# Transposing the LoRA activations of an HGRN and MoE-LoRA kernel by VectorE and ScalarE instead of TensorE

## The chip, the cores and the metric

The kernel runs on one core of a Trainium2 chip. The metric is the device time of one execution in microseconds (us). Three runs of the kernel before took 526.72, 526.89 and 528.19 us; their median is 526.89 us.

## What is computed

Two sequences of 2048 tokens, width 512, go through a gated linear recurrence and then a linear layer with eight LoRA experts (rank 16), of which each token uses two:

```
x = x + attn(layernorm(x))
  i = silu(x Wi) * sigmoid(-(x Wf));  a = sigmoid(x Wf)
  o_t = a_t * o_(t-1) + i_t                       # scan over the tokens
  attn = (rms(o) * g_norm_weight * silu(x Wg)) Wo
x = x + ffn(layernorm(x))
  out = x W^T;  logits = x gate_w^T
  wmat = top-2 weights, softmax, normalised, * 16 # 0 for the other six experts
  h[t, e, r]  = sum_h x[t, h] A[e, r, h]
  hw[t, e, r] = h[t, e, r] * wmat[t, e]
  ffn = out + sum_{e, r} hw[t, e, r] B[e, o, r]
```

## The kernel before

The 4096 tokens are cut into eight blocks of 512 tokens, alternating between the two sequences. Each product is made in fp32r with every operand split into a high part (`_h`) and a remainder (`_l`), as three matmuls (lines 899, 900, 901 of `product`). The five engines have queues written out by hand; semaphores tie them together. A loop (`flow`) makes one step per block. A step runs the attention part of the block `now` and, in between, the expert part of the block before it, `prev`; it also prepares the first norm of the next block, `nxt`. The last block's expert part follows the loop as a tail.

In a step TensorE does this, in order: for each of the four feature chunks c = 0 to 3 the projections F, I and G of `now` (three times 12 matmuls of 512 columns, into `psum_f`, `psum_i`, `psum_g`); behind chunk 2 `expert_first(prev)`, the half of W that shares its columns with A and the gate, which gives h and the logits; behind chunk 3 `lora_transposes(prev)` (line 957), `expert_second(prev)` (979), one small matmul pair for the RMS sums (`rms_sums`, 993) and `attention_out(now, n)` for four token tiles n (1003).

`expert_second` makes, for each of the four token tiles n of 128, the remaining W columns 0 to 323 (`w_half`, 12 matmuls of 324 columns) and the LoRA product with B (`lora`, three matmuls per column range) in one PSUM bank (`bank_e2(n)`). LoRA needs the weighted activations hw with their 128 expert-rank columns on the partitions, so hw (128 tokens x 128, four tiles) has to be transposed to hwT. TensorE does it in `lora_transposes` into the bank `tp[0]`; ScalarE copies that to `hwT_h` (`hw_hi`, line 514) and VectorE takes the remainder into `hwT_l` (`hw_lo`, 718). `expert_second` does the W halves of tiles 0 and 1 first, then waits for `s_hwlo`, then LoRA of tiles 0 and 1 in two column ranges (324 and 188 columns, `w_then_lora`), then for tiles 2 and 3 LoRA in one range of 512 columns and the W half behind it. Each tile ends with `s_e2`.

VectorE around this place, for chunk 3: `silu_i` (650), `scan` (655, 660, 663), `hw_lo`, `gated` (667, 669, 674), `og_lo` (678), then `squares_transposed` (733) and `partial_sums` (738), which feed `rms_sums`; then, mixed, `norm1_centre` and `norm1_apply` of the next block (619, 625; two parts each), the four outputs `final(prev, n)` (727), `mean_square` (747) and `t1_lo` (634), and then `residual` of `now` (753) with norm 2. `attention_out(now, n)` overwrites a bank that a `final` reads, so it waits for (2, 3, 3, 4) of them. `final` of tiles 2 and 3 waits until the store of tile 0 or 1 has left `outb`.

ScalarE has in chunk 3 the sigmoids of F, I and G (438, 439, 443, 449), `hw_hi`, the square of o (459) and `og_hi` (465).

For the blocks 1 to 6 the kernel already makes the transpose of the second norm's output without TensorE: VectorE transposes 32x32 blocks in place (783), and ScalarE moves of 32 partitions x 256 elements (line 420, `x2_moves`, 32 a step) put the blocks where they belong. The tile `xn` that holds them is not read after chunk 1 until norm 2 of the same step.

## Time and profile before

| | |
|---|---|
| median of three runs | 526.89 us |
| the profiled execution | 526.38 us |
| its span, first to last instruction | 524.6 us |
| mean granted TensorE clock | 0.996 of full speed |
| TensorE matmuls busy | 515.6 us (98%) |
| VectorE busy | 416.8 us (79%) |
| ScalarE busy | 281.9 us (54%) |
| GpSimd busy | 56.0 us (11%) |

The time of a profiled execution is its span and the start and end around it. Busy shares are means over the whole span; what a wait is worth is read from the timeline of the place where it lies. Matmuls overlap, so the distance from one start to the next is what one of them costs, not its duration. The list of waits gives, for each waiting line, who released it, the total, how often, and the longest.

### The profile page before, as it was taken

The page shows a single profiled execution, that of the slowest core. Times are in us where ns is not written, and L with a number is a line of the kernel's source. Part 1 is how long each engine was busy: PE and PEld are TensorE (multiplying, and loading weights), DVE is VectorE, ACT ScalarE, POOL GpSimd, SP SyncE. Part 2 cuts the span into 40 slices and gives each one's busy share as a digit, 9 for nine tenths or more (in the row PEclk, how much of TensorE's full clock was granted, in tenths as well). Part 3 has the DMA queues.
Part 4 walks back from the last instruction along what each step waited for, and adds up shares of the span by engine and source line. Part 5 has one row for each costly group of instructions (what it writes and reads, how often), then busy time and mean ns, then how long its engine had stood idle before and what let it go on. Part 6 is the DMA issues. An engine that isn't in the chain of part 4 may idle for free.

```text
span 524.6 us, 7248 instructions
## 1 busy us (share of the span) xinstructions
PE 515.6 (98%) x2598; PEld 440.6 (84%) x2598; DVE 416.8 (79%) x795; ACT 281.9 (54%) x620; POOL 56.0 (11%) x71
## 2 busy tenths in 40 slices
PE   7999899999999999999999999999999999999997
PEld 7878688898898888988889988889888888898887
DVE  7779997699668987789758997689966898678573
ACT  5686235521996149941699207973199623973020
POOL 3030210012000120002100020000300012000110
PEclk9999899999999999999999999999999999999999
DMA  7821040011301231012400114002140110000202
GB/s 260 324 99 43 0 161 0 33 69 46 135 2 41 81 121 40 1 42 81 161 0 1 61 62 160 1 1 102 26 156 1 41 73 8 1 1 2 80 1 80
DMA packets 15796, 34.07 MB, mean 65 GB/s; under 512 B 1680, under 2 KB 1680, under 8 KB 15632
## 3 DMA queue, kind: packets, MB, share of 16 engines
q1 hardware_dynamic: 15760, 33.61, 17.6%
q8 instruction: 20, 0.33, 0.3%
q14 instruction: 16, 0.13, 0.1%
HBM read 25.18 MB, written 8.42 MB: 64 GB/s over the span
## 4 chain that ended last, share of the span: by engine, by line
PE 88%; DVE 6%; DMA 3%; ACT 1%; issue 1%; SPq 0%; DVEq 0%; ACTq 0%
PE psum_m L899 10%; PE psum_m L900 10%; PE psum_m L901 10%; PE psum_f L899 5%; PE psum_f L901 5%; PE psum_f L900 5%; PE psum_i L900 5%; PE psum_i L901 5%; PE psum_i L899 5%; PE psum_g L900 5%; PE psum_g L899 5%; PE psum_g L901 5%; PE psum_t L899 3%; PE psum_t L901 3%; PE psum_t L900 3%; DMA x_seq<-in_x 2%
## 5 line engine op out<-in xcount | busy, mean ns | idle before, releaser
L899 PE MATMUL psum_m<-wffn_h,x2T_h 128*128 128x324 f32 x188 | 59.2, 315 | 0.0
L438 ACT ACTIVATE decay<-psum_f 128x512 f32<-128x512 f32 x32 | 18.6, 583 | 74.4 <-PE psum_f L901 73.9
L900 PE MATMUL psum_m<-wffn_l,x2T_h 128*128 128x324 f32 x188 | 58.3, 310 | 0.0
L901 PE MATMUL psum_m<-wffn_h,x2T_l 128*128 128x324 f32 x188 | 58.2, 310 | 0.0
L899 PE MATMUL psum_f<-xnT_h,wproj_h 128*128 128x512 f32 (+1 forms) x132 | 52.4, 397 | 2.3 <-DVE xnT_l L634 2.2
L901 PE MATMUL psum_f<-xnT_h,wproj_l 128*128 128x512 f32 (+1 forms) x132 | 51.7, 392 | 0.0
L900 PE MATMUL psum_f<-xnT_l,wproj_h 128*128 128x512 f32 (+1 forms) x132 | 51.7, 391 | 0.0
L899 PE MATMUL psum_g<-xnT_h,wproj_h 128*128 128x512 f32 x128 | 50.7, 396 | 0.3 <-DVE gate L667 0.3
L899 PE MATMUL psum_i<-xnT_h,wproj_h 128*128 128x512 f32 x128 | 50.6, 396 | 0.0
L900 PE MATMUL psum_i<-xnT_l,wproj_h 128*128 128x512 f32 x128 | 50.6, 395 | 0.0
L900 PE MATMUL psum_g<-xnT_l,wproj_h 128*128 128x512 f32 x128 | 50.6, 395 | 0.0
L901 PE MATMUL psum_i<-xnT_h,wproj_l 128*128 128x512 f32 x128 | 50.6, 395 | 0.0
L901 PE MATMUL psum_g<-xnT_h,wproj_l 128*128 128x512 f32 x128 | 50.5, 395 | 0.0
L660 DVE TENSOR_TENSOR_SCAN o<-decay,carry,value 128x512 f32<-128x512 f32 x32 | 41.6, 1300 | 1.1
L408 ACT ACTIVATE xnT_h<-xT 128x1024 fp32r<-128x1024 f32 x14 | 14.9, 1063 | 50.7 <-DVE xT L625 50.7
L420 ACT ACTIVATE stats_bc<-xn 32x256 f32<-32x256 f32 x96 | 39.8, 414 | 2.2
L420 ACT ACTIVATE outb<-xn 32x256 f32<-32x256 f32 x96 | 39.8, 414 | 2.2
L899 PE MATMUL psum_m<-wo_h,ogT_h 128*128 128x512 f32 x96 | 38.6, 402 | 0.0
L901 PE MATMUL psum_m<-wo_h,ogT_l 128*128 128x512 f32 x96 | 37.9, 395 | 0.0
L900 PE MATMUL psum_m<-wo_l,ogT_h 128*128 128x512 f32 x96 | 37.9, 395 | 0.0
L650 DVE TENSOR_TENSOR value<-psum_i,value 128x512 f32<-128x512 f32 x32 | 22.1, 691 | 18.9 <-ACT value L443 18.9
L899 PEld LDWEIGHTS psum_m<-wffn_h,x2T_h 128*128 128x128 f32 x188 | 35.3, 188 | 0.8
(182 smaller groups left out, 1246.4 us busy)
## 6 DMA issues: line engine op xcount, KB each, us to landing
x_seq<-in_x SPq DMA_DIRECT2D x7, 1024.0 KB, 5.4
xT<-in_xT SPq DMA_DIRECT2D x7, 1024.0 KB, 7.6
out<-outb SPq DMA_DIRECT2D x28, 256.0 KB, 2.0
stats_bc<-stats_row SPq DMA_DIRECT2D x7, 512.0 KB, 3.5
x_seq<-in_x SPq DMA_DIRECT2D x4, 256.0 KB, 3.3
x<-in_wo SPq DMA_DIRECT2D x1, 1024.0 KB, 6.2
out<-x SPq DMA_DIRECT2D x4, 256.0 KB, 2.0
x<-in_wproj SPq DMA_DIRECT2D x3, 256.0 KB, 4.0
```

The lines of the kernel that those rows point to most:

```text
L408: nc.scalar.activation(chunks_of(xnT_h, k), chunks_of(xT, k), ACT.Copy).then_inc(s_t1hi, NK // 2)
L420: nc.scalar.activation(dst, src, ACT.Copy).then_inc(s_x2mv, 1)
L438: nc.scalar.activation(decay[:, :], bank[QF][:, :], ACT.Sigmoid).then_inc(s_decay, 1)
L650: nc.vector.tensor_tensor(value[:, :], bank[QI][:, :], value[:, :], ALU.mult).then_inc(s_u, 1)
L660: nc.vector.tensor_tensor_scan(o[:, :], decay[:, :], value[:, :], state, ALU.mult, ALU.add).then_inc(s_scan, 1)
L899: nc.tensor.matmul(dst, lh, rh, start=start and t == 0, stop=False)
L900: nc.tensor.matmul(dst, lh, rl, start=False, stop=False)
L901: last = nc.tensor.matmul(dst, ll, rh, start=False, stop=stop and t == len(terms) - 1)
```

## The change

For every block but the last, hw is transposed without TensorE:

- VectorE, right behind hw, transposes it by 32x32 blocks in one 128x512 instruction into `xn[:, 0]` (`hw_blocks`).
- ScalarE moves the sixteen groups of blocks (source quarter q, target quarter r) to `xn[:, 1]` (`hw_moved`), each 32 partitions x 128 elements: four before the sigmoid of G, four behind the square, eight behind `og_hi`. `hw_hi` follows them and reads `hw_moved` instead of PSUM.
- `hw_lo` on VectorE moves from behind the scan to behind `partial_sums`, and the order of the outputs and of the next block's norm 1 behind it changes.
- TensorE drops the four transposes in the loop. `expert_second` does all four W halves, then waits for `s_hwlo`, then all four LoRA products in two column ranges each.
- The last block keeps the old way.

On ScalarE, chunk 3 of a middle step, before (names are out<-in; `inject<-o` is the square of o):

```order
L438 ACTIVATE decay<-psum_f 128x512
L439 ACTIVATE inject<-psum_f 128x512
L443 ACTIVATE value<-psum_i 128x512
L449 ACTIVATE gate<-psum_g 128x512
L514 ACTIVATE hwT_h<-psum_t 128x512
L459 ACTIVATE inject<-o 128x512
L465 ACTIVATE ogT_h<-gate 128x512
L408 ACTIVATE xnT_h<-xT 128x1024 x2
```

and with the change:

```order
L441 ACTIVATE decay<-psum_f 128x512
L442 ACTIVATE inject<-psum_f 128x512
L446 ACTIVATE value<-psum_i 128x512
L522 ACTIVATE xn<-xn 32x4x32 x4
L452 ACTIVATE gate<-psum_g 128x512
L462 ACTIVATE inject<-o 128x512
L522 ACTIVATE xn<-xn 32x4x32 x4
L468 ACTIVATE ogT_h<-gate 128x512
L522 ACTIVATE xn<-xn 32x4x32 x8
L532 ACTIVATE hwT_h<-xn 128x512
L411 ACTIVATE xnT_h<-xT 128x1024 x2
```

The moves are the rows `xn<-xn`. `hwT_h` goes from ahead of the square to behind `og_hi` and the last eight moves.

On VectorE, from behind the scan of chunk 3 to the third output, before:

```order
L718 TENSOR_TENSOR hwT_l<-psum_t,hwT_h 128x512
L667 TENSOR_TENSOR gate<-psum_g,gate 128x512
L669 TENSOR_TENSOR gate<-o,gate 128x512
L674 TENSOR_TENSOR osum<-osum,inject 128x512
L678 TENSOR_TENSOR ogT_l<-gate,ogT_h 128x512
L733 STREAM_TRANSPOSE inject<-osum 128x512
L738 TENSOR_REDUCE osq_part<-inject 128x16
L619 TENSOR_TENSOR xT<-xT,stats_bc 128x1024
L727 TENSOR_TENSOR outb<-psum_m,x 128x512
L625 TENSOR_TENSOR xT<-xT,stats_bc 128x1024
L727 TENSOR_TENSOR outb<-psum_m,x 128x512
L619 TENSOR_TENSOR xT<-xT,stats_bc 128x1024
```

and with the change, from the last product of `gated` on:

```order
L697 TENSOR_TENSOR osum<-osum,inject 128x512
L701 TENSOR_TENSOR ogT_l<-gate,ogT_h 128x512
L760 STREAM_TRANSPOSE inject<-osum 128x512
L765 TENSOR_REDUCE osq_part<-inject 128x16
L745 TENSOR_TENSOR hwT_l<-xn,hwT_h 128x512
L642 TENSOR_TENSOR xT<-xT,stats_bc 128x1024
L648 TENSOR_TENSOR xT<-xT,stats_bc 128x1024
L754 TENSOR_TENSOR outb<-psum_m,x 128x512 x2
L642 TENSOR_TENSOR xT<-xT,stats_bc 128x1024
L754 TENSOR_TENSOR outb<-psum_m,x 128x512
L774 TENSOR_SCALAR ms<-psum_t 32x4 x4
L648 TENSOR_TENSOR xT<-xT,stats_bc 128x1024
```

`hwT_l` has moved from the front of the first piece to behind `osq_part`; the first output now stands behind centre and apply of part 0, with centre of part 1 behind the second.

The whole diff:

```diff
--- before.py
+++ after.py
@@ -200,6 +200,7 @@
         s_oT, s_part = sem("osum_transposed"), sem("osq_part_ready")
         s_t1lo, s_t2lo, s_hwlo = sem("t1_lo"), sem("t2_lo"), sem("hw_lo")
         s_x1w, s_top, s_topi, s_gap = sem("x1_rest"), sem("top_ready"), sem("topi_ready"), sem("gap_ready")
+        s_hwsq, s_hwmv = sem("hw_squares_transposed"), sem("hw_squares_moved")
         s_eq, s_pick, s_wmat, s_hw = sem("eq_ready"), sem("pick_ready"), sem("wmat_ready"), sem("hw_ready")
         s_ob, s_ms, s_x1 = sem("out_ready"), sem("ms_ready"), sem("x1_ready")
         s_bn1, s_mv1, s_ve1, s_xn1 = sem("bn1_done"), sem("mv1_done"), sem("ve1_ready"), sem("xn1_ready")
@@ -233,6 +234,8 @@
             if is_block(b, 1):
                 return h[:, :, :].rearrange("p n e -> p (n e)")[:, 0:D]
             return stats_bc[:, n % 2 * 2:n % 2 * 2 + 2, :, :].rearrange("p n s t -> p (n s t)")
+
+        hw_blocks, hw_moved = xn[:, 0, :], xn[:, 1, :]
 
         def out_tile(b, n):
 
@@ -509,9 +512,24 @@
                 nc.scalar.activation(topw[:, :, 0], gap[:, :], ACT.Sigmoid).then_inc(s_topw, 1)
                 nc.scalar.activation(topw[:, :, 1], gap[:, :], ACT.Sigmoid, scale=-1.0).then_inc(s_topw, 1)
 
+            def hw_moves(b, columns):
+
+                act.wait_ge(s_hwsq, b.j + 1)
+                for r in columns:
+                    for q in range(NSQ):
+                        src = hw_blocks[q * SQ:(q + 1) * SQ].rearrange("p (n r t) -> p n r t", r=NSQ, t=SQ)[:, :, r]
+                        dst = hw_moved[r * SQ:(r + 1) * SQ].rearrange("p (n q t) -> p n q t", q=NSQ, t=SQ)[:, :, q]
+                        nc.scalar.activation(dst, src, ACT.Copy).then_inc(s_hwmv, 1)
+
             def hw_hi(b):
-                act.wait_ge(s_hwt, b.j + 1)
-                nc.scalar.activation(hwT_h[:, :], tp[0][:, :], ACT.Copy).then_inc(s_hwhi, 1)
+                if b is LAST:
+                    act.wait_ge(s_hwt, 1)
+                    src = tp[0][:, :]
+                else:
+                    act.wait_ge(s_hwmv, NSQ * NSQ * (b.j + 1))
+                    act.wait_ge(s_e2, NT * b.j)
+                    src = hw_moved
+                nc.scalar.activation(hwT_h[:, :], src, ACT.Copy).then_inc(s_hwhi, 1)
 
 
             act.wait_ge(s_const, 2)
@@ -543,14 +561,14 @@
                         scale_wo((0, 1))
                     if prev is None and c == 2:
                         split_weights(G_FFN3)
+                    if prev is not None and c == 3:
+                        hw_moves(prev, (0,))
                     output_gate(now, c)
                     if prev is None and c == 1:
                         scale_wo((2, 3))
                     if prev is None and c == 3:
                         split_weights(G_FFN2)
                         split_weights(G_B)
-                    if prev is not None and c == 3:
-                        hw_hi(prev)
                     if moves and c == 1:
                         x2_moves(prev, c, (2, 3))
                     if is_block(prev, 0) and c == 1:
@@ -561,12 +579,17 @@
                     elif c == 2 and nxt is not None:
                         norm1_sums(prev, nxt)
                     square(now, c)
+                    if prev is not None and c == 3:
+                        hw_moves(prev, (1,))
                     if c == 0 and prev is None:
                         norm1_sums(prev, nxt)
                     if is_block(prev, 0) and c == 0:
                         t2_hi(prev, 0)
                         t2_hi(prev, 1)
                     og_hi(now, c)
+                    if prev is not None and c == 3:
+                        hw_moves(prev, (2, 3))
+                        hw_hi(prev)
                     if moves and c < 2:
                         x2_hi(prev, c)
                     if prev is not None and c == 2:
@@ -712,10 +735,14 @@
                                         h[:, :, 0:ER].rearrange("p n (e r) -> p n e r", r=R),
                                         wmat[:, :, :].unsqueeze(3).broadcast_to([P, NT, E, R]),
                                         ALU.mult).then_inc(s_hw, 1)
+                if b is not LAST:
+                    dve.wait_ge(s_hw, b.j + 1)
+                    nc.vector.transpose(hw_blocks, hw[:, :, :].rearrange("p n e -> p (n e)")).then_inc(s_hwsq, 1)
 
             def hw_lo(b):
                 dve.wait_ge(s_hwhi, b.j + 1)
-                nc.vector.tensor_tensor(hwT_l[:, :], tp[0][:, :], hwT_h[:, :].bitcast(F32),
+                src = tp[0][:, :] if b is LAST else hw_moved
+                nc.vector.tensor_tensor(hwT_l[:, :], src, hwT_h[:, :].bitcast(F32),
                                         ALU.subtract).then_inc(s_hwlo, 1)
 
             def final(b, n, src):
@@ -827,8 +854,6 @@
                         norm2_apply(prev, 2)
                         norm2_apply(prev, 3)
                     scan(now, c)
-                    if prev is not None and c == 3:
-                        hw_lo(prev)
                     if is_block(prev, 0) and c == 1:
                         t2_lo(prev, 2)
                         t2_lo(prev, 3)
@@ -854,23 +879,33 @@
                     if c == 2 and nxt is not None:
                         norm1_send(nxt)
                 squares_transposed(now)
-                if prev is not None:
+                if prev is None:
+                    norm1_centre(nxt, 0)
                     partial_sums(now)
-                for n in range(NT):
-                    if nxt is not None and n % 2 == 0:
-                        norm1_centre(nxt, n // 2)
-                    if prev is None and n == 0:
-                        partial_sums(now)
-                    if prev is not None:
-                        final(prev, n, bank_e2(n))
-                    if nxt is not None and n % 2 == 0:
-                        norm1_apply(nxt, n // 2)
-                    if n == 2:
-                        mean_square(now)
-                        if nxt is not None:
-                            t1_lo(nxt, 0)
-                if nxt is not None:
+                    norm1_apply(nxt, 0)
+                    norm1_centre(nxt, 1)
+                    norm1_apply(nxt, 1)
+                    mean_square(now)
+                    t1_lo(nxt, 0)
                     t1_lo(nxt, 1)
+                else:
+                    partial_sums(now)
+                    hw_lo(prev)
+                    if nxt is not None:
+                        norm1_centre(nxt, 0)
+                        norm1_apply(nxt, 0)
+                    final(prev, 0, bank_e2(0))
+                    final(prev, 1, bank_e2(1))
+                    if nxt is not None:
+                        norm1_centre(nxt, 1)
+                    final(prev, 2, bank_e2(2))
+                    mean_square(now)
+                    if nxt is not None:
+                        norm1_apply(nxt, 1)
+                    final(prev, 3, bank_e2(3))
+                    if nxt is not None:
+                        t1_lo(nxt, 0)
+                        t1_lo(nxt, 1)
                 residual(now, 0)
                 for n in range(1, NT):
                     residual(now, n)
@@ -882,8 +917,6 @@
                     for i in range(2):
                         dve.wait_ge(s_out[i], (prev.j + 1) * (NT // 2 * 16))
                     norm2_apply(now, NT - 1)
-                if prev is not None:
-                    dve.wait_ge(s_hwt, prev.j + 1)
 
             flow(step)
             expert_inputs(LAST)
@@ -978,17 +1011,13 @@
 
             def expert_second(b):
 
-
-                for n in range(2):
-                    pe.wait_ge(s_x1w, NT * b.j + n + 2)
+                for n in range(NT):
+                    if n != 2:
+                        pe.wait_ge(s_x1w, NT * b.j + (2, 3, 0, 4)[n])
                     w_half(bank_e2(n), n, True)
                 pe.wait_ge(s_hwlo, b.j + 1)
-                for n in range(2):
+                for n in range(NT):
                     w_then_lora(bank_e2(n), n)
-                for n in range(2, NT):
-
-                    lora(bank_e2(n), n, slice(0, D), True, False)
-                    w_half(bank_e2(n), n, False).then_inc(s_e2, 1)
 
             def rms_sums(b):
 
@@ -1051,7 +1080,6 @@
                 projection(now, 3, QI)
                 projection(now, 3, QG)
                 if prev is not None:
-                    lora_transposes(prev)
                     expert_second(prev)
                 if prev is None:
                     first_attention_out(now)
```

## Rows read from the trace of the kernel before

**Rows 1.** the page, part 1 (busy us) and part 4 (chain that ended last).

```profile
PE 515.6 (98%) x2598; PEld 440.6 (84%) x2598; DVE 416.8 (79%) x795; ACT 281.9 (54%) x620; POOL 56.0 (11%) x71
...
PE 88%; DVE 6%; DMA 3%; ACT 1%; issue 1%; SPq 0%; DVEq 0%; ACTq 0%
```

**Rows 2.** waits of TensorE: waiting line <- releaser: total us, times, longest.

```profile
PE psum_f L899 <- DVE xnT_l L634: 2.2, 1, 2.2
```

**Rows 3.** timeline (start us, us, what), TensorE, 228 to 240 us.

```profile
228.74 0.60 PE L960 MATMUL psum_t<-ident,hw 128*128 128x128 f32 x4
...
229.32 0.31 PE L900 MATMUL psum_m<-wffn_l,x2T_h 128*128 128x324 f32 x1
...
232.72 0.31 PE L899 MATMUL psum_m<-wb_h,hwT_h 128*128 128x324 f32 x1
...
233.47 0.34 PE L899 MATMUL psum_m<-wb_h,hwT_h 128*128 128x324 f32 x1
...
234.26 0.42 PE L899 MATMUL psum_m<-wb_h,hwT_h 128*128 128x512 f32 x1
...
239.25 0.29 PE L1000 MATMUL psum_t<-osq_part,quads 128*128 128x16 f32 x2
239.38 0.47 PE L899 MATMUL psum_m<-wo_h,ogT_h 128*128 128x512 f32 x1
```

**Rows 4.** the same view, VectorE, 225 to 238 us.

```profile
225.41 0.69 DVE L711 TENSOR_TENSOR hw<-h,wmat 128x512 f32<-128x512 f32 x1
...
226.77 0.69 DVE L650 TENSOR_TENSOR value<-psum_i,value 128x512 f32<-128x512 f32 x1 [0.55 <-ACT value L443]
...
228.22 1.28 DVE L660 TENSOR_TENSOR_SCAN o<-decay,carry,value 128x512 f32<-128x512 f32 x1
...
233.37 0.70 DVE L733 STREAM_TRANSPOSE inject<-osum 128x512 f32<-128x512 f32 x1
...
234.72 1.22 DVE L619 TENSOR_TENSOR xT<-xT,stats_bc 128x1024 f32<-128x1024 f32 x1
235.85 0.68 DVE L727 TENSOR_TENSOR outb<-psum_m,x 128x512 f32<-128x512 f32 x1
...
237.59 0.68 DVE L727 TENSOR_TENSOR outb<-psum_m,x 128x512 f32<-128x512 f32 x1
```

**Rows 5.** the same view, ScalarE, 226 to 230 us.

```profile
226.14 0.60 ACT L443 ACTIVATE value<-psum_i 128x512 f32<-128x512 f32 x1 [0.36 <-PE psum_i L901]
228.94 0.60 ACT L449 ACTIVATE gate<-psum_g 128x512 f32<-128x512 f32 x1 [2.20 <-PE psum_g L901]
...
229.91 0.64 ACT L459 ACTIVATE inject<-o 128x512 f32<-128x512 f32 x1
```

**Rows 6.** page, part 5: out<-in xcount, busy, mean ns; the wide moves.

```profile
L420 ACT ACTIVATE outb<-xn 32x256 f32<-32x256 f32 x96 | 39.8, 414 | 2.2
```

**Rows 7.** timeline, ScalarE, 192 to 222 us.

```profile
192.09 3.49 ACT L420 ACTIVATE stats_bc<-xn 32x256 f32<-32x256 f32 x8
195.60 0.60 ACT L443 ACTIVATE value<-psum_i 128x512 f32<-128x512 f32 x1
...
220.79 0.61 ACT L505 ACTIVATE h<-psum_m 128x136 f32<-128x136 f32 x3
221.28 0.29 ACT L505 ACTIVATE h<-psum_t 128x136 f32<-128x136 f32 x1
```

**Rows 8.** timeline, VectorE, 503 us (last step).

```profile
503.51 0.54 DVE L779 TENSOR_SCALAR xn<-x,mv,rstd 128x512 f32<-128x512 f32 x1
```

**Rows 9.** timeline, TensorE, 504 us.

```profile
504.19 0.63 PE L910 MATMUL psum_g<-ident,xn 128*128 128x128 f32 x4 [0.40 <-DVE xn L779]
```

**Rows 10.** page, part 6: DMA issues, count, KB, us to landing.

```profile
out<-outb SPq DMA_DIRECT2D x28, 256.0 KB, 2.0
```

**Rows 11.** timeline, VectorE, first chunk of a step, 196 us.

```profile
196.30 0.69 DVE L650 TENSOR_TENSOR value<-psum_i,value 128x512 f32<-128x512 f32 x1 [1.41 <-ACT value L443]
```

**Rows 12.** stretch: PE, PEld, DVE, ACT, POOL busy, granted clock, DMA.

```profile
60.00:63.00 3.00, 3.00 (x8) 2.32 (x8) 2.80 (x6) 0.00 (x0) 0.67 (x2) 0.52 0.00 0
```

## The prediction

> **What bounds the kernel now.** I read the page's busy shares first: TensorE is busy 98% of the span and the chain of work that ended last lies on it for 88% [rows 1]. Then the list of TensorE's waits: its longest is 2.2 us near the start, before block 1's projections, and nothing in the six alike steps that follow holds it [rows 2]. So time falls only where TensorE's own instructions go, and rises wherever the change makes it wait. Last I read the timelines of TensorE, ScalarE and VectorE in one middle step (about 214 to 251 us); the same place comes again every 62.6 us. All working below uses that step's clock, and a price per step is multiplied at the end. The change acts in seven steps, those whose previous block is 0 to 6.
>
> **TensorE's own instructions.** From the start of the four hw transposes to the second matmul of the first W half are 0.58 us (228.74 to 229.32) [rows 3]. Two W halves have 24 matmuls; the 23 from 229.32 to 232.72 took 3.40 us, so 0.148 us each. Without the transposes the second W matmul comes 0.148 us after the start: 0.43 us are saved. Against this, tiles 2 and 3 now do LoRA in two column ranges, six matmuls, where three of 512 columns stood. The split form took 0.75 us for tile 0 and 0.79 for tile 1 (232.72, 233.47, 234.26) [rows 3]. Four of them are 0.75 + 3 x 0.79 = 3.12 us. Before, all LoRA products took 239.25 - 232.72 less two W halves (3.55) = 2.98 us. So 0.14 us are added, and 0.29 us per step is the net gain if TensorE waits for nothing new: 7 x 0.29 = 2.0 us. That is the whole possible gain, since the four W halves (48 x 0.148 = 7.10 us) only change their place. TensorE would reach the first LoRA product at 228.74 + 7.10 = 235.84 and attention_out(0) at 235.84 + 3.12 + 0.13 (the rms matmul, 239.25 to 239.38 [rows 3]) = 239.09, where it was 239.38.
>
> **When is hwT_l ready?** Before, it hung on one copy from PSUM behind the transposes. Now it hangs on 16 small ScalarE moves.
> VectorE: hw ends at 225.41 + 0.69 = 226.10; the added 128x512 transpose, priced by the same instruction on osum at 233.37, 0.70 us [rows 4], ends at 226.83. Most of it falls in the 0.55 us in which VectorE had waited for value [rows 4]; I put 0.10 us of delay on the scan, so it ends at 228.22 + 1.28 + 0.10 = 229.60.
> ScalarE: the first four moves lie between value (until 226.74) and gate (from 228.94, after a wait of 2.20 us) [rows 5] and are hidden; that cover would hold up to 2.1 us. The other twelve are not. Square follows the scan: 229.63 to 230.27 (0.64 us, as at 229.91 [rows 5]); four moves; og_hi; eight moves; the split into hwT_h; and VectorE's hwT_l.
> What one move costs is the number that decides. The trace has no 32x128 move; it has two groups of 96 moves of 32x256 between the same kinds of tiles. One takes 0.414 us [rows 6], and eight in a row 3.51 us from start to the next instruction (192.09 to 195.60) [rows 7]: 0.439 us each, so each begins after the one ahead has ended, plus 0.025. By length, 0.64 us for 512 elements and 0.414 for 256 make 0.88 ns an element, so 128 elements take about 0.30 us and **a move about 0.33 us**. The bounds are far apart. From above, 0.44 us, the wide move's own. From below, 0.165 us, the pitch of the 128x136 copies of h, which do overlap (220.79 to 221.28 for three) [rows 7]. I take 0.33, because the wide moves are the nearest row: 32 partitions, a group of partitions that changes from one to the next (there the target, here the source), same function.
> So: four moves from 230.29 to 231.61 (og is ready by then: its two products of 0.69 us follow gate's end at 229.54 and the scan, to near 231.1); og_hi 0.64 to 232.25; eight moves 2.64 to 234.90; hwT_h 0.64 to 235.55; hwT_l starts 235.58 and ends 236.27 (0.69, as for hw [rows 4]). From VectorE to a waiting TensorE are 0.14 us: xn ended 503.51 + 0.54 = 504.05 [rows 8], the matmul began 504.19 [rows 9]. TensorE starts LoRA at **236.4 instead of 235.84**: a new wait of 0.56 us.
>
> **What is late next.** VectorE sits behind hw_lo with everything else. It now stands after partial_sums, and both products with the statistics' first half come before the first output. hw_lo 235.58; centre 236.19; apply waits for centre's end (1.22), 237.44; final(0) one pitch later (1.13 us, 234.72 to 235.85 [rows 4]) at 238.57; final(1) at 239.18 (0.61: 237.59 - 235.85 - 1.13), until 239.87. attention_out(0) writes the bank that final(1) reads, so it starts at 239.87 + 0.14 = **240.0**. From the wait for hwT_l alone it would be 236.4 + 3.12 + 0.13 = 239.65. Before, final(1) was over at 238.27 and nobody waited. Per middle step 240.0 - 239.38 = **+0.6 us**. In the seventh step there is no next block's centre and apply, so only the first wait counts: 239.65 - 239.38 = +0.27 us.
> Further down VectorE is late but covered. final(2) waits until tile 0's store has landed (2.0 us from issue [rows 10]): 239.26 + 2.0 gives about 241.4 where the queue is free at 240.9, so another 0.5 us. attention_out(1) needs final(2) by 242.8, and has it by 242.1. I count 1.9 us of lateness at residual(0). It falls into the 1.41 us that VectorE waits before the next step's first chunk [rows 11] plus the 0.6 us by which TensorE is later too: 2.0 us of cover, just enough. norm1_send stands behind the new transpose, so SyncE stores and broadcasts the statistics 0.7 us later; centre, which reads them, comes 1.5 us later (236.2 for 234.72), and that covers it.
> The Trainium skill, page "VectorE: DVE Perf Modes", section "Rules for kernel authors", advises TensorE for a 128x128 transpose whose result may go to PSUM; by it this change goes the dearer way. The rows bear it out here: 0.43 us of TensorE for all four transposes.
>
> **The sum.** Six steps x 0.6 + 0.27 = +3.9 us. The profiled execution took 526.38 us (span 524.6), so 530.3; the median shown is 526.89, 0.5 above it, so I put the forecast at **530.8 us**, 0.7% slower.
>
> **The rivals.**
> 1. *The moves overlap* (faster). At 0.165 to 0.25 us a move the twelve exposed ones take 2.0 to 3.0 us instead of 4.0; hwT_l is ready before 235.84 and final(1) before 239.0; the whole gain stays: 526.89 - 2.0 = 524.9. For it speak the h copies [rows 7]; against it the eight wide moves in 3.51 us. The point from which it decides is 0.256 us a move; at 0.28 the step breaks even. Chance 0.15.
> The Trainium skill, page "ScalarE: Activation LUTs", section "What ACT_TABLE_LOAD costs", gives 186 ns plus 0.833 ns an element and an overlap of about 93 ns between neighbours. An estimate by that page is 0.20 us a move, which is this rival; for the 256-wide move it would be 0.31 us where the trace has 0.44, so the trace does not follow its overlap here.
> 2. *In between*: a move of 0.26 to 0.30 us, or a fixed cost of mine that is 0.4 us too high; gain and waits cancel, 526 to 528. Chance 0.12.
> 3. *The waits bring the clock down.* After the 2.2 us wait [rows 2] the stretch from 60 to 63 us had a granted clock of 0.52 [rows 12], that is its lower level of 1.2 GHz, so about half of 3 us was lost, 1.5 us. Six times that on top is 540. Against it: behind the 0.40 us wait at 504.19 [rows 9] four transposes took 0.63 us, against 0.60 with no wait [rows 3]. Chance 0.05.
> 4. *VectorE's lateness runs into the next step*: the cover of 2.0 us against 1.9 is thin. If ScalarE's wide x2 moves or the first chunk then start 0.3 us later and that reaches TensorE, 6 x 0.3 adds 1.8: about 532.6. The first projection that waits for that chunk is I of chunk 1, four projections into the step, which speaks against. Chance 0.07.
>
> **How the numbers follow.** My forecast's own case, a move of 0.31 to 0.36 us (per step +0.36 to +0.96), covers 529 to 533; chance 0.61. This kernel's measurement can tell about 0.3% (1.6 us) from no change. Faster by more is rival 1, 0.15; within it is rival 2, 0.12; slower is the forecast with rivals 3 and 4, 0.73. The range leaves out the most of rival 1 and rival 3: 525.6 to 534. The bound of 0.44 us a move would give 6 x 1.9 + 1.6 = 13 us more, 540, outside it, as the length of a move is surely in its price.
>
> **What the profile of the changed kernel would show.** TensorE's waits should name hwT_l with about 0.5 us seven times and outb's final with about 0.3 us six times. The moves of xn should take 0.30 us each and eight of them 2.6 to 2.7 us. Four LoRA pairs should take 3.1 us. If eight moves take under 2.1 us and TensorE still has no waits, rival 1 is right. If the granted clock falls to 1.2 GHz behind the new waits, rival 3; if VectorE's wait before a step's first chunk is gone and ScalarE's x2 moves start late, rival 4. I would be wrong altogether if some other reader of the banks or of xn holds the engines first.

## The result, and the profile after

The changed kernel took 531.0 us (median of four runs, 530.22 to 532.03) where the kernel before took 527.03 (526.72 to 528.19) beside it: a ratio of 1.010 with a 95% interval of 1.0079 to 1.0121. Timed again later, in five rounds, it took 530.05 against 526.64 us, 1.0073 (1.0057 to 1.0088). It is slower by 3.4 to 4.0 us. The profiled execution took 530.22 us, its span 528.4 (before 524.6).

The page of the changed kernel, parts 1 and 4, against [rows 1]:

```profile
PE 514.9 (97%) x2612; PEld 440.2 (83%) x2612; DVE 420.9 (80%) x802; ACT 318.3 (60%) x732; POOL 56.0 (11%) x71
...
ACT 34%; PE 28%; DVE 24%; issue 9%; DMA 4%; SPq 1%; DVEq 0%; ACTq 0%
```

TensorE has lost 0.7 us of work and the span is 3.8 us longer. The chain of work that ended last lay on TensorE for 88%; now it lies on ScalarE for 34%, on VectorE for 24% and on TensorE for 28%. TensorE is still busy for 97%: its share of busy time alone would not show this.

Its waits (total us, times, longest), against [rows 2]:

```profile
PE psum_m L932 <- DVE hwT_l L745: 3.1, 7, 0.7
PE psum_f L932 <- DVE xnT_l L657: 2.2, 1, 2.2
...
PE psum_m L932 <- DVE outb L754: 1.0, 6, 0.2
```

The wait near the start is the old one. The one for `hwT_l` comes seven times, the one for the outputs (`outb`, which `attention_out(0)` needs) six times, as the change has it: once per step, and no output wait in the last one.

TensorE in the same middle step, against [rows 3] (everything lies 0.10 us later on the clock of this trace, 228.84 for 228.74):

```profile
228.84 0.31 PE L932 MATMUL psum_m<-wffn_h,x2T_h 128*128 128x324 f32 x1
...
235.79 0.31 PE L934 MATMUL psum_t<-wffn_h,x2T_l 128*128 128x324 f32 x1
236.47 0.42 PE L932 MATMUL psum_m<-wb_h,hwT_h 128*128 128x324 f32 x1 [0.36 <-DVE hwT_l L745]
...
237.34 0.34 PE L932 MATMUL psum_m<-wb_h,hwT_h 128*128 128x324 f32 x1
...
239.68 0.32 PE L1029 MATMUL psum_t<-osq_part,quads 128*128 128x16 f32 x2
240.16 0.47 PE L932 MATMUL psum_m<-wo_h,ogT_h 128*128 128x512 f32 x1 [0.17 <-DVE outb L754]
```

The W halves begin at once, 48 of them to 235.94. The last W matmul starts at 235.79 and LoRA's first at 236.47: 0.68 us apart, where 0.15 is usual, so TensorE lost 0.53 us. The list shows 0.36, because the modelled end of a matmul lies later than the start of the next could be. From 236.47 to the rms matmul at 239.68 are 3.21 us for four LoRA pairs. Then 0.48 us to `attention_out(0)`, where before it was 0.13: another 0.35 us.

ScalarE, against [rows 5]:

```profile
227.03 1.31 ACT L522 ACTIVATE xn<-xn 32x128 f32<-32x128 f32 x4 [0.19 <-DVE xn L740]
229.04 0.60 ACT L452 ACTIVATE gate<-psum_g 128x512 f32<-128x512 f32 x1 [0.70 <-PE psum_g L934]
229.74 0.63 ACT L462 ACTIVATE inject<-o 128x512 f32<-128x512 f32 x1
230.40 1.31 ACT L522 ACTIVATE xn<-xn 32x128 f32<-32x128 f32 x4
231.74 0.63 ACT L468 ACTIVATE ogT_h<-gate 128x512 fp32r<-128x512 f32 x1
232.39 2.64 ACT L522 ACTIVATE xn<-xn 32x128 f32<-32x128 f32 x8
235.06 0.63 ACT L532 ACTIVATE hwT_h<-xn 128x512 fp32r<-128x512 f32 x1
```

The four moves from 227.03 are hidden: gate still waits 0.70 us for TensorE behind them. The other twelve are not. Eight take 2.64 us and the next instruction starts 2.67 us after their start, **0.333 us each**.

VectorE, against [rows 4] and [rows 11]:

```profile
226.28 0.71 DVE L740 STREAM_TRANSPOSE xn<-hw 128x512 f32<-128x512 f32 x1
...
228.42 1.28 DVE L683 TENSOR_TENSOR_SCAN o<-decay,carry,value 128x512 f32<-128x512 f32 x1
...
235.72 0.69 DVE L745 TENSOR_TENSOR hwT_l<-xn,hwT_h 128x512 fp32r<-128x512 f32 x1 [1.29 <-ACT hwT_h L532]
236.33 1.22 DVE L642 TENSOR_TENSOR xT<-xT,stats_bc 128x1024 f32<-128x1024 f32 x1
...
238.73 1.28 DVE L754 TENSOR_TENSOR outb<-psum_m,x 128x512 f32<-128x512 f32 x2
...
241.59 0.69 DVE L754 TENSOR_TENSOR outb<-psum_m,x 128x512 f32<-128x512 f32 x1 [0.45 <-DMA out<-outb]
...
247.08 0.74 DVE L780 SCALAR_TENSOR_TENSOR x<-psum_m,rr,x_seq 128x512 f32<-128x512 f32 x1
...
259.67 0.65 DVE L673 TENSOR_TENSOR value<-psum_i,value 128x512 f32<-128x512 f32 x1
```

`hwT_l` waits 1.29 us for ScalarE. The two outputs start at 238.73, the second ends near 240.0, and `attention_out(0)` follows at 240.16. The output behind them waits 0.45 us for a store to land. `residual` comes at 247.08 (before 244.80, so 2.2 us later by the steps' own clocks), and the last row is the first chunk of the next step: where VectorE waited 1.41 us before, it no longer waits.

How long a step is can be read from one rms matmul to the next:

```profile
239.68 0.32 PE L1029 MATMUL psum_t<-osq_part,quads 128*128 128x16 f32 x2
...
303.27 0.32 PE L1029 MATMUL psum_t<-osq_part,quads 128*128 128x16 f32 x2
...
366.85 0.32 PE L1029 MATMUL psum_t<-osq_part,quads 128*128 128x16 f32 x2
```

Before, every step was 62.59 us (rms matmul at 239.25 in [rows 3], and at 301.83 a step later). Here the two that these rows bound are 63.59 and 63.58, the other four 63.16 to 63.33. This length is free of what happens near the start, where kernels differ by up to 2 us from one execution to the next, and so the experiments are read by it first. Below, a step goes from its rms matmul to the next. The six steps hold six of the seven waits for `hwT_l` and all six waits for the outputs; the first wait for `hwT_l` lies ahead of them.

### The profile page after: what moved, and what is told of

Same layout as the page of the kernel before. It is cut to its first block, busy times and chain, and to the rows that moved or that the text cites. A ratio compares the mean times of both kernels' runs of the same rounds, so it can differ in the third digit from the quotient of the medians.

```text
span 528.4 us, 7395 instructions
## 1 busy us (share of the span) xinstructions
PE 514.9 (97%) x2612; PEld 440.2 (83%) x2612; DVE 420.9 (80%) x802; ACT 318.3 (60%) x732; POOL 56.0 (11%) x71
## 4 chain that ended last, share of the span: by engine, by line
ACT 34%; PE 28%; DVE 24%; issue 9%; DMA 4%; SPq 1%; DVEq 0%; ACTq 0%
ACT outb L423 7%; ACT stats_bc L423 6%; ACT xn L522 5%; PE psum_m L932 5%; PE psum_m L933 4%; PE psum_m L934 4%; DVE o L683 4%; DMA x_seq<-in_x 2%; ACT stats_bc L495 2%; DVE value L678 2%; ACT value L446 2%; DVE gate L692 2%; DVE xT L642 2%; ACT ogT_h L468 2%; PE psum_f L932 2%
## 5 line engine op out<-in xcount | busy, mean ns | idle before, releaser
L522 ACT ACTIVATE xn<-xn 32x128 f32<-32x128 f32 x112 | 34.5, 308 | 4.5 <-DVE xn L740 1.6
```

Source lines behind the costliest of these rows:

```text
L522: nc.scalar.activation(dst, src, ACT.Copy).then_inc(s_hwmv, 1)
```

## The experiments

The lengths of the six steps in each profile (us, worked out from the rms matmuls), their sum against the kernel before, and the timed ratio with its interval:

| kernel | steps | sum less before | ratio (95%) |
|---|---|---|---|
| before | 62.58 to 62.59 | 0 | |
| changed | 63.16 63.27 63.59 63.58 63.20 63.33 | +4.61 | 1.010 (1.0079 to 1.0121) |
| a2, changed again | 63.20 63.33 63.55 63.49 63.17 63.32 | +4.54 | 1.0073 (1.0057 to 1.0088) |
| p1, TensorE's order only | 62.75 to 62.76 | +1.00 | 1.002 (1.0005 to 1.0034) |
| d8, eight exposed moves | 62.32 to 62.33 | -1.56 | 0.996 (0.9944 to 0.9975) |
| d16, sixteen exposed | 64.48 to 64.91, last 66.46 | +14.31 | 1.0252 (1.0228 to 1.0277) |
| m1, same quarter | 62.32 to 62.34 | -1.55 | 0.9965 (0.9949 to 0.998) |
| v1, outputs first | 62.86 to 63.26 | +2.47 | 1.0041 (1.0025 to 1.0056) |
| v2, six ahead | 62.69 to 63.11 | +1.51 | 1.0022 (1.0009 to 1.0036) |
| v3, v1 and v2 together | 62.41 to 62.73 | -0.39 | 0.9997 (0.9983 to 1.0012) |
| v5, four moves by VectorE | 62.32 to 62.33 | -1.56 | 0.9971 (0.9954 to 0.9988) |
| o1, four output tiles | 63.14 to 63.25 | +3.61 | 1.0077 (1.0063 to 1.009) |
| o2, v3 with four tiles | 62.35 to 62.45 | -1.01 | 0.996 (0.9945 to 0.9974) |
| v6, v5 with four tiles | 62.32 to 62.33 | -1.56 | 0.9955 (0.9939 to 0.997) |

### Is it TensorE's order, or the moves?

The theory: TensorE's two new waits are the loss, and both come from the twelve moves that nothing covers. The rival: the loss is in TensorE's new order and the banks.

**p1** keeps TensorE's transposes and makes hwT as before, and takes only the new order of TensorE and of the outputs:

```diff
 def expert_second(b):
     for n in range(NT):
...
+        if n == 3:
+            pe.wait_ge(s_hwlo, b.j + 1)
         w_half(bank_e2(n), n, True)
...
+    lora_transposes(prev)
     expert_second(prev)
```

> The theory so far (the new waits for hwT_l and for the outputs, both set by ScalarE's twelve exposed moves, are the loss): here TensorE keeps its four transposes and hwT is made the old way; only TensorE's order (four W halves, then four LoRA products in two column ranges) and VectorE's new order of outputs are changed. TensorE should wait nowhere new; per step it pays only the split of two LoRA products, 0.14 us, so 7 x 0.14 = +1.0 us on the kernel before: 528.0 us. Rival 'the order itself' (the loss is in TensorE's new order and the banks, not in the moves): about as slow as the changed kernel, 531 us, with waits of TensorE for outb.

Measured: 527.13 us against 526.28, steps 0.16 us longer. TensorE's longest wait in it is the old one, and neither `hwT_l` nor `outb` is in the list:

```profile
PE psum_f L922 <- DVE xnT_l L647: 2.1, 1, 2.1
```

The order costs what the two split LoRA products cost, and the rival falls.

**d8** leaves the last four moves out, so a quarter of hwT is missing and its output is not the kernel's; **d16** makes them twice:

```diff
-hw_moves(prev, (2, 3))
+hw_moves(prev, (2,))                         # d8
...
+hw_moves(prev, (2,))                         # d16
+hw_moves(prev, (3,), target=xn[:, 2, :])
+hw_moves(prev, (3,))
```

> The changed kernel without the last four of the sixteen moves (a quarter of hwT is left out), so eight exposed moves instead of twelve. Theory: hwT_l comes 4 x 0.33 = 1.3 us earlier, before TensorE is done with its W halves and early enough for the outputs; no wait is left and the whole gain of 0.29 us a step shows: 527.0 - 2.0 = 525.0 us. Rival 'VectorE is too full' (its added transpose and its late queue set the pace): VectorE still waits nowhere before a step's first chunk and the time stays above 528. Rival 'the order itself': 531 us, as no TensorE instruction is changed.

> The changed kernel with four more moves (the last four are made twice, once to an unused part of xn), sixteen exposed instead of twelve. Theory: each further move costs its 0.33 us in each of the seven steps, 4 x 0.33 x 7 = 9.3 us more: 540.3 us, all of it in TensorE's wait for hwT_l, which grows from 0.4 to about 1.7 us. Rivals that put the loss elsewhere: well under 536.

Measured: d8 524.18 us, 2.1 below the kernel before; d16 540.06, 13.8 above it. In d8 neither new wait is in TensorE's list; in d16 it reads

```profile
PE psum_m L934 <- DVE hwT_l L747: 12.6, 7, 2.0
...
PE psum_m L934 <- DVE outb L756: 1.0, 6, 0.2
```

The wait for `hwT_l` went from 3.1 to 12.6 us, the one for the outputs stayed at 1.0. So four moves more cost 9.5 us in seven steps, 0.34 us a move, and four fewer free TensorE wholly: its steps are 62.33 us, 0.26 less than before. That is the whole gain of the change, since with no waits only TensorE's instructions are left. VectorE's extra transpose is in both.

The last step of d16 is 66.46 us, 1.6 more than its longest other one, and this is the mechanism of rival 3. Behind its wait for `hwT_l` the granted clock fell to 0.50, that is 1.2 GHz:

```profile
501.51 0.59 PE L934 MATMUL psum_m<-wb_h,hwT_h 128*128 128x324 f32 x1 [1.94 <-DVE hwT_l L747]
```

```profile
502.00:504.00 2.00, 2.00 (x10) 2.00 (x9) 0.69 (x1) 0.00 (x0) 0.00 (x0) 0.50 0.00 0
```

The four LoRA products behind it took 4.80 us instead of 3.17 to 3.21. Behind the six other waits of that run (starts held by 1.8 to 2.2 us) the clock stayed. So a wait of this length can cost more than itself; the changed kernel's, at most 0.9 us, did not in its two profiles.

### Why does a move cost 0.33 us?

**m1** has the same moves, but each reads the quarter of partitions that it writes. The blocks then never change their quarter, so hwT has other contents and the output is not the kernel's:

```diff
-src = hw_blocks[q * SQ:(q + 1) * SQ].rearrange("p (n r t) -> p n r t", r=NSQ, t=SQ)[:, :, r]
+src = hw_blocks[r * SQ:(r + 1) * SQ].rearrange("p (n r t) -> p n r t", r=NSQ, t=SQ)[:, :, q]
```

> The changed kernel with the sixteen moves of the same size and targets, each reading the quarter of partitions that it writes, so that four in a row keep their quarters (the blocks are then not transposed across quarters: hwT is wrong in content). Theory 'a move waits for the one ahead only because its quarter of partitions differs': three of four moves start about 0.12 us sooner, eight take 2 x 0.33 + 6 x 0.20 = 1.9 us instead of 2.64, hwT_l comes 1.2 us earlier, TensorE waits nowhere new, 525.0 us. Rival 'small moves of 32 partitions never overlap': eight still take 2.64 us and the time stays 531 us.

Measured: 524.24 us, a ratio of 0.9965. ScalarE in the middle step:

```profile
224.74 0.91 ACT L522 ACTIVATE xn<-xn 32x128 f32<-32x128 f32 x4
...
228.11 0.91 ACT L522 ACTIVATE xn<-xn 32x128 f32<-32x128 f32 x4
...
229.70 1.83 ACT L522 ACTIVATE xn<-xn 32x128 f32<-32x128 f32 x8
231.56 0.63 ACT L532 ACTIVATE hwT_h<-xn 128x512 fp32r<-128x512 f32 x1
```

Eight moves take 1.83 us instead of 2.64 and four 0.91 instead of 1.31, on instructions of the same size. In the trace's records of the single moves, one whose quarters are those of the one ahead starts 0.20 to 0.21 us behind it, before the other's end (each takes about 0.3 us). The fifth of the eight changes its quarters, and starts 0.31 us behind the fourth, after its end. It too reads the quarter that it writes, so it is the change from one move to the next that costs, and not that a move crosses quarters. In the changed kernel each move reads another quarter than the one ahead, and all eight start 0.33 us apart. The wide moves, 0.025 us behind the end of the one ahead [rows 7], fit this too. The Trainium skill, page "VectorE: DVE Perf Modes", section "Two Vector instructions with no wait between them", states for VectorE that an instruction whose start quadrant differs from the last one's is held until all earlier ones have finished; here ScalarE's moves do the same, 0.31 to 0.33 us apart where the quarter changes and 0.20 where it does not.

### Are there one or two waits, and what bounds the step behind them?

**v1** puts the first two outputs ahead of a product of the next block's norm, **v2** puts two more moves ahead of gate, **v3** does both:

```diff
 norm1_centre(nxt, 0)
-norm1_apply(nxt, 0)
 final(prev, 0, bank_e2(0))
 final(prev, 1, bank_e2(1))
+norm1_apply(nxt, 0)                          # v1, v3
...
 hw_moves(prev, (0,))
+hw_moves(prev, (1,), range(2))               # v2, v3, ahead of gate
...
-hw_moves(prev, (1,))
+hw_moves(prev, (1,), range(2, NSQ))
```

> The changed kernel, with the first two outputs ahead of the first part's product with the second statistics row on VectorE. Theory 'two waits in a row, each worth its size': final(1) no longer holds the bank of attention_out(0), 0.35 us less in six steps, 2.1 us faster than the changed kernel, ratio to the kernel before 1.004. Rival 'VectorE and ScalarE already run in a closed chain through the step' (in the changed kernel's trace VectorE waits nowhere before a step's first chunk, and TensorE's wait for hwT_l grows when its step starts sooner): what TensorE gains at the outputs it loses again at hwT_l in the next step; under 1 us faster than the changed kernel, ratio 1.007 to 1.009.

> The changed kernel with six of the sixteen moves ahead of the sigmoid of G instead of four (two more in the 0.7 us in which ScalarE waits for TensorE there), so ten exposed. Both theories: hwT_l comes 0.66 us sooner, TensorE does not wait for it any more and at most 0.02 us for the outputs; the gain of 0.29 us a step is just eaten: about equal to the kernel before, ratio 1.000 (0.998 to 1.002).

> Six moves ahead of the sigmoid of G and the first two outputs ahead of the product as well. Theory: TensorE waits nowhere new, the whole 0.29 us a step is left: 2.0 us faster than the kernel before, ratio 0.996. If VectorE's lateness into the next step is still a bound: between 0.998 and 1.001.

Measured: v1 527.86 us, v2 527.70, v3 526.05, against 526.12. TensorE's new waits, in v1 and in v2 (v3 has the last of these lines alone):

```profile
PE psum_m L932 <- DVE hwT_l L745: 2.8, 7, 0.7
```

```profile
PE psum_m L933 <- DVE outb L755: 0.9, 5, 0.2
...
PE psum_m L933 <- DVE hwT_l L746: 0.2, 1, 0.2
```

v1 takes the outputs' wait away and keeps nearly all of the other; its steps sum to 2.14 us less than the changed kernel's, as two waits in a row, each worth its size, would have it (2.1), and not as the closed chain would (under 1). v2 takes the other away and keeps the outputs'. So there are two waits, each with its own edit. v2 and v3 missed their marks by 0.2 to 0.4% though: v3's steps are 62.41 to 62.73 us, not 62.33, with hardly a wait listed. A start held by less than the 0.16 us by which matmuls overlap isn't listed: four LoRA products take 3.15 to 3.23 us in v3, and 3.12 in d8, where `hwT_l` is there long before.

**o1** tests what makes some steps longer: it has four output tiles instead of two, so no output waits for a store. In the changed kernel VectorE waits for a store once in every step, and twice in the second of the two long ones:

```profile
305.16 0.69 DVE L754 TENSOR_TENSOR outb<-psum_m,x 128x512 f32<-128x512 f32 x1 [0.44 <-DMA out<-outb]
...
308.18 0.69 DVE L754 TENSOR_TENSOR outb<-psum_t,x 128x512 f32<-128x512 f32 x1 [0.44 <-DMA out<-outb]
```

```diff
-return x1[:, n, :] if b is LAST else outb[:, n % 2, :]
+return x1[:, n, :] if b is LAST else outb[:, n, :] if n < 2 else xn[:, n, :]
...
-if n >= 2 and b is not LAST:
-    dve.wait_ge(s_out[n % 2], b.j * (NT // 2 * 16) + 16)
```

> The changed kernel as it is, once more, beside the others of this call. Ratio to the kernel before 1.0075 to 1.010. From the start of one step's rms matmul to the next: 63.2 us where nothing unusual comes, 63.5 to 63.6 in one or two steps where a store lands late or VectorE starts late, as in the first profile; these steps need not be the same ones again.

> The changed kernel with four output tiles instead of two (outputs 2 and 3 go to unused parts of xn), so that they wait for no store. Theory 'lateness of VectorE is spent cover': VectorE is 0.45 us earlier at residual, the steps of 63.5 us become 63.2, TensorE's two new waits stay: 0.7 to 1 us faster than the changed kernel. Rival 'the stores are as harmless as the first prediction had them': no difference. Were the stores themselves the loss, it would be near the kernel before.

> Six moves ahead of the sigmoid of G, the first two outputs ahead of the product, and four output tiles. In the run without the latter the steps were 62.41 to 62.73 us where 62.33 is what TensorE needs. Theory 'lateness': all seven come near 62.4, 0.3 us of them less in two steps: ratio 0.998. Rival: as without them, 1.000.

Measured: in a2 the same two steps are the long ones again. In o1 they are gone, all six are 63.14 to 63.25, and they sum to 0.93 us less than in a2; TensorE's waits are

```profile
PE psum_m L931 <- DVE hwT_l L745: 2.3, 7, 0.4
...
PE psum_m L931 <- DVE outb L752: 0.7, 4, 0.2
```

that is, 2.3 us for `hwT_l` instead of 3.1. The timed medians (530.77 against 530.05) don't show it. In o2 the steps are 62.35 to 62.45 us, 0.62 us less in all than v3, and the ratio is 0.996 where v3 had 0.9997; of that difference only about 0.7 us is left when executions of the same granted clock are compared, since more of v3's ran at the lower one.

This does not show that the stores made the long steps, because o1 and o2 also change VectorE's list of instructions, and the traces hold something else. The first long step has one store wait, as its neighbours have. VectorE's instructions come in it as in the step before, until the weighting of `pick` (the choice of the two experts, ahead of hw) starts 0.36 us late:

```profile
225.07 0.23 DVE L728 SCALAR_TENSOR_TENSOR pick<-pick,topw 128x64 f32<-128x64 f32 x1 [0.36 <-ACT topw L513]
...
288.65 0.22 DVE L728 SCALAR_TENSOR_TENSOR pick<-pick,topw 128x64 f32<-128x64 f32 x1 [0.72 <-ACT topw L513]
```

The releaser that is named is not the cause:

```profile
287.99 0.19 ACT L513 ACTIVATE topw<-gap 128x4 f32<-128x4 f32 x1
```

`topw` was done at 288.18, and VectorE's semaphore wait ahead of `pick` at 288.24; `pick` begins 0.40 us behind that, where 0.05 is usual. The kernel before stops at the same place, and it cost nothing there:

```profile
287.87 0.23 DVE L705 SCALAR_TENSOR_TENSOR pick<-pick,topw 128x64 f32<-128x64 f32 x1 [0.71 <-ACT topw L510]
```

So do all ten profiles in which VectorE's list has 1062 records (before, changed, a2, p1, d8, d16, m1, v1, v2, v3): the stop of 0.40 us is always ahead of the same instruction, the 576th. The four with lists of another length (o1, o2, v5, v6) don't have it there, and v5 keeps the store waits. Shorter stops, put down to "issue", stand in the second long step (0.18 us) and in the last one (0.29 us), in the kernel before as well. What the stops are is open. In the changed kernel VectorE goes from hw over the new transpose to the scan without a wait, and ScalarE's square and moves follow, so a stop ahead of hw reaches `hwT_l` almost in full. Before, hw was done 2.6 us ahead of TensorE's transposes and VectorE waited 0.55 us for `value` behind it [rows 3, rows 4], which covered the stop.

The second store wait does add something: behind it VectorE is 0.4 us later than in the neighbouring steps, and ScalarE's wide x2 moves of the next step are 0.17 us later. With the stop of 0.18 us that makes the second long step. In a2 a step with two store waits and no stop took 63.33 us, 0.16 more than the shortest.

### A version that beats both

**v5** lets VectorE make four of the moves, where it waits for ScalarE anyway, with v1's outputs; **v6** adds the output tiles:

```diff
 gated(now, c)
+if prev is not None and c == 3:
+    hw_moves_dve(prev, 3)   # nc.vector.tensor_copy, same four blocks
...
-hw_moves(prev, (2, 3))
+hw_moves(prev, (2,))
```

> Four of the moves (the last target quarter) are made by VectorE behind chunk 3's osum, where it waits for ScalarE, and the first two outputs stand ahead of the product; ScalarE has eight exposed moves. Theory: hwT_l comes about 0.8 us sooner, TensorE waits nowhere new, ratio 0.996. Rival 'VectorE is full': its queue gets 1.1 us longer, and what it then does late (residual, norm 2) delays ScalarE's next step; ratio 0.999 or above.

> Four moves by VectorE, the first two outputs ahead of the product, four output tiles. Steps are at 62.33 us without the tiles already, so nothing more is to be had in them: ratio 0.997 as before, the same within 0.1%. Faster than that only if a late store had ever held a step in the timed runs that the profile did not show.

Measured: v5 524.47 us against 526.12, v6 523.88 against 526.64, a ratio of 0.9955. VectorE in v5:

```profile
229.98 0.69 DVE L698 TENSOR_TENSOR osum<-osum,inject 128x512 f32<-128x512 f32 x1
230.70 0.98 DVE L748 COPY xn<-xn 32x128 f32<-32x128 f32 x4
231.70 0.69 DVE L702 TENSOR_TENSOR ogT_l<-gate,ogT_h 128x512 fp32r<-128x512 f32 x1
...
233.05 0.69 DVE L773 TENSOR_REDUCE osq_part<-inject 128x16 f32<-128x512 f32 x1
233.66 0.68 DVE L753 TENSOR_TENSOR hwT_l<-xn,hwT_h 128x512 fp32r<-128x512 f32 x1
```

Four moves take 0.98 us there, 0.25 us each, cheaper than ScalarE's. `hwT_l` follows `partial_sums` without a wait, and all steps are TensorE's own 62.33 us. v6 is no faster than v5 in its steps; where executions of the same granted clock are compared, both are 0.3 to 0.4% faster than the kernel before. So the transposes can leave TensorE for such a gain, if the moves are shared.

## Why the prediction was right, point by point

- **The bound and the possible gain.** 0.29 us a step if TensorE waits nowhere: the runs without waits show 0.26 (62.33 for 62.59). The price of the two splits, 0.14, measured 0.16 in p1. Four LoRA pairs took 3.12 us in d8, as predicted, and 3.21 behind the wait.
- **The price of a move.** 0.33 us predicted from the 256-wide rows and their missing overlap, 0.333 measured, and 0.34 from d16. This was the number that decided between faster and slower, as rival 1 said: m1, whose moves mostly do overlap, is on rival 1's side with 0.9965. The nearness of the wide moves, for which 0.33 was chosen, was that they change their group of partitions from one to the next; m1 shows this to be the cause.
- **The wait for `hwT_l`.** 0.56 us predicted, 0.53 lost in the middle step; LoRA was put at 236.4 and came at 236.47, on a clock that is 0.10 us later. From start to start, 0.44 to 0.60 us are lost in five of the seven steps and 0.84 and 0.89 in the two long ones, 4.25 in all. The list of waits has 3.1: it undercounts, as it goes by the modelled ends.
- **The outputs' wait.** final(1) was put to hold `attention_out(0)` for 0.35 us: 0.35 measured, and v1 took away 2.14 us where 6 x 0.35 is 2.1.
- **The sum per step.** +0.6 predicted, and +0.57 to +0.74 measured in four of the six, but **+1.0 in two**. Two terms failed there. "VectorE is late but covered, just enough" failed: 1.9 us of lateness were 2.2, and the 1.41 us of cover are all gone in the trace. This is rival 4, to which I gave 0.07, but it explains only about half of what the second long step has too much, by the second store wait. The other term was missing: the stop ahead of `pick` stands in the trace of the kernel before, under cover, and the new transpose uses up the 0.55 us of VectorE's wait that was part of this cover; the sum has nothing for it. It is what the first long step has too much.
- **The last step** was sized at +0.27; its `attention_out(0)` came 63.01 us after the one before it, +0.42; a stop of 0.29 us lies in that step.
- **The total.** 530.8 us predicted, 531.0 and 530.05 measured: closer than its parts, and partly by luck. The six steps were to be 6 x 0.6 = 3.6 us longer and are 4.6 longer, yet the timed difference is only 3.4 to 4.0. The start gives the rest back: from the first rms matmul to the second, the profile before took 59.93 us and that of the changed kernel 58.73, because TensorE ran at its lower clock there in the one [rows 12] and not in the other. Executions of each kernel fall into two groups by their mean granted clock. At 0.997 or less the changed kernel took 531.4 to 532.0 us, against medians of 526.3 to 526.7 for the kernel before in the later rounds; at 0.999 or more 530.0 to 530.3, against 525.2 to 525.5. So at the same clock it is about 5 us slower, which fits the 4.6 us of the six steps.
- **The clock** (rival 3) did not fall behind any of the new waits of the changed kernel: the granted clock is 1.00 over the span. In d16 it did behind one of seven waits four times as long, for 1.6 us.

## What to carry to other kernels

When work is moved off the bound engine, its price is the chain that replaces it, from the last input to the first user, and only what nothing covers counts: with twelve uncovered moves of 0.33 us the change loses 0.7%, with ten (v2) it still loses, with eight (d8) they are free. Take the cost of an instruction from start to start of its nearest kin in the trace, not from its duration or from kin that overlap. And read every queue behind a step that becomes late, down to the next iteration: a wait that an engine loses there may have been the cover of something, as the 0.55 us for `value` were for the stop ahead of `pick`. Where a wait is put down to a releaser, look whether that one had ended long before.

## What the runs showed of the hardware

- On ScalarE, a small move of 32 partitions starts 0.20 us behind the last if both work on the same quarters of partitions, and 0.31 to 0.33 us behind it if a quarter changes (m1 and the changed kernel). The same move on VectorE, changing its quarter, costs 0.25 us (v5).
- VectorE stopped for 0.40 us ahead of one and the same instruction of its list in ten of fourteen profiles, with its semaphore wait already over; when the length of the list changed, the stop was gone from there.
- The same wait can be followed by either level of TensorE's clock, as in d16. Behind the 2.2 us wait near 58 us the kernel before ran at half clock [rows 12]; the changed kernel has the same wait there, and the same stretch (columns as there) is at full clock:

```profile
60.00:63.00 3.00, 2.97 (x13) 2.46 (x14) 2.80 (x6) 0.00 (x0) 0.76 (x1) 1.00 0.00 0
```

13 matmuls instead of 8 in 3 us, about 1.5 us between two executions. Both kinds occur with one kernel: of the changed kernel's first four runs, the two with a mean clock of 0.997 took 531.7 and 532.03 us, those with 0.999 and 1.000 took 530.31 and 530.22. A difference of 0.3% needs medians of several runs, or the length of a step.
